# Two 16-bit places per step in one load, and a ring of eight PSUM banks, in a two-layer relational graph network

## The chip, the cores and the metric

The kernel runs on one core of a Trainium2 chip. The metric is the device time of one execution in microseconds (us).

## The reference, cut to what matters

50,000 nodes with 128 channels, 25,000 edges sorted by target, 10 relations. Both layers have the same form:

```python
def _rgcn_layer(x, src, dst, edge_type, w_rel, root, bias):
    N = x.shape[0]
    seg = dst * NUM_REL + edge_type
    xs = x[src]
    sums = jax.ops.segment_sum(xs, seg, num_segments=N * NUM_REL)
    cnt = jax.ops.segment_sum(jnp.ones(seg.shape, x.dtype), seg, num_segments=N * NUM_REL)
    mean = (sums / jnp.maximum(cnt, 1.0)[:, None]).reshape(N, NUM_REL, -1)
    return jnp.einsum('nrd,rdo->no', mean, w_rel) + x @ root + bias
...
edge_type = jnp.argmax(msg[:, NODE_EMB_DIM:-NODE_EMB_DIM], axis=1).astype(jnp.int32)
h = jax.nn.relu(_rgcn_layer(x, src, dst, edge_type, w_rel1, root1, b1))
return _rgcn_layer(h, src, dst, edge_type, w_rel2, root2, b2)
...
h = jnp.maximum(_layernorm(x, axis=-1), 0.0)
x = x + _L0_gnn_ref(h, node_vec, edge_weight, edge_attr_42, ...)
```

## The kernel before, in words

The kernel first multiplies and then sums. A layer has two stages.

**Products.** The edges are sorted by relation into tiles of 128 rows, and each tile is multiplied by its relation's 128x128 weights; each tile of 128 nodes is multiplied by the root weights. Eight tiles are an item. TensorE turns an item with `turn` (L1161) and multiplies it with `product` (L1175); ScalarE or VectorE takes the results out of PSUM. The four PSUM tensors `Td[0:2]` and `Md[0:2]`, of one bank (512 columns of f32) each, serve the turned rows and the products. Edge products go to a table in DRAM (`slots1`, `slots2`), node products stay in SBUF (`acc`, 30 groups of 1,024 nodes) or go to DRAM and come back later. In layer 1 VectorE computes, between the items, the tables that the second stage runs on (`step_tiles` to `step_weights`, L858 to L956).

**Sums.** The edge products are fetched again in the order of their target nodes: 196 tiles of 128 edges (`NT`), each by one indirect DMA from GpSimd (L566), in groups of eight, into the four-deep ring `eg`. 391 blocks of 128 nodes (`NB`) lie along the other axis. A walk over both axes, sorted, has 586 steps (`WALK`): each step adds one edge tile to one node block with one matmul, `one_hot.T @ eg`, where VectorE makes the 128x128 `one_hot` from the table of places (L987), four steps (a "quad") at a time, in a ring of 12. 147 quads (`QUADS`) make 49 units (`UNITS`) of three quads. Which edge tile and which node block a step has depends on the data: the addresses of its operands come from registers of TensorE's sequencer.

The node blocks are summed in PSUM: `sums` is one tensor of four banks, `G[0..3]`, and bank m (four node blocks) has the place `m % 4`. ScalarE copies the node products of a bank from `acc` into PSUM (`cleared`, L1099), TensorE adds the edge tiles with `start=False`, and ScalarE copies the bank back into `acc` (`summed`, L1109). `cleared(i)` waits until bank i-4 has been summed. SyncE then stores the group.

What orders the work around the change:

- TensorE's queue, `adds` (L1272 to L1290). At the head of each unit, two registers are loaded from SBUF (`value_load` of `need` and `clear`, L1277, L1278), and TensorE waits for so many groups fetched (`ready`) and so many banks filled (`clear`). In each quad one 32-bit word is loaded (`tile_at`, L1283). It holds the four tiles' places, 5 bits each, shifted left by 7; each step takes its place out of it by shift and mask (`at`, L1286), and the place in PSUM from the step's number less the tile's place (`to`, L1287). The quad waits for its four one-hots (`hot`).
- VectorE makes the one-hots of quad q when quad q-3 has been added (L985).
- GpSimd fetches a group when the last step of the group four before it has been added (L611).
- ScalarE's queue, `sums_of` (L1112): four times `cleared`, then `summed(i)` and `cleared(i+4)` by turns, 98 banks (`BANKS`). `summed` reads from a table (`done_at`, L1105) how many quads must have been added.
- Four matmuls of the identity with 512 columns (L1268), `start=True`, fill the four banks once before layer 1's sums. They leave PSUM in the state in which matmuls with `start=False` add to what ScalarE has put there. ScalarE waits for them (`bits`, L1121).

Of the kernel before, what the change touches and what calls it, by code (L numbers as in the profile page):

```python
# [3 lines left out]

F32, I32, BF16 = mybir.dt.float32, mybir.dt.int32, mybir.dt.bfloat16
ALU, ACT, AX = mybir.AluOpType, mybir.ActivationFunctionType, mybir.AxisListType

P = 128
# [38 lines left out]
O_RING = 12  # L47
X_RING = 5
SORT_RING = 8
SORT_W = 340  # L50
# [62 lines left out]
def wait(eng, sem, value):  # L113

    if value > 0:
        eng.wait_ge(sem, value)
# [27 lines left out]
def build(nc, x, src, dst, attr, w_rel1, root1, b1, w_rel2, root2, b2, out):  # L144
    ctx = ExitStack()
    with ctx:
        def sb(name, shape, dt=F32):
            return ctx.enter_context(nc.sbuf_tensor(name, shape, dt))
# [95 lines left out]
        starts = sb("starts", [1, 2], I32)  # L244
        tile_at = sb("tile_at", [1, QUADS], I32)
        clear_up, clear_down = sb("clear_up", [1, UNITS], I32), sb("clear_down", [1, UNITS], I32)
# [7 lines left out]

        ps = [ctx.enter_context(nc.psum_tensor(f"bank{n}", [P, HC], F32)) for n in range(4)]
        Td, Md = ps[0:2], ps[2:4]
        sums = ctx.enter_context(nc.psum_tensor("sums", [P, 4 * HC], F32))
        G = [sums[:, q * HC:(q + 1) * HC] for q in range(4)]

# [387 lines left out]
        def _(dve):  # L647
# [248 lines left out]
            def step_places():  # L896

                o = slice(0, 1)
                quads = lambda v: v[o].rearrange("p (q k) -> p q k", k=4)
                units = lambda v: v[o].rearrange("p (u n) -> p u n", n=12)  # L900
# [3 lines left out]
                own.done(V.tensor_copy(row_c[o], row_b[o]))  # L904
                a, c = quads(row_a), quads(row_c)
                own.done(V.scalar_tensor_tensor(c[:, :, 0], c[:, :, 1], 32.0, c[:, :, 0], ALU.mult, ALU.add))
                own.done(V.scalar_tensor_tensor(c[:, :, 0], c[:, :, 2], 1024.0, c[:, :, 0], ALU.mult, ALU.add))
                own.done(V.scalar_tensor_tensor(tile_at[:, :], c[:, :, 3], 32768.0, c[:, :, 0], ALU.mult, ALU.add))
                V.tensor_scalar(tile_at[:, :], tile_at[:, :], 7, None, ALU.logical_shift_left)
                V.tensor_copy(need_up[:, :], units(row_a)[:, :, 11])  # L910
# [120 lines left out]
        def _(act):  # L1031
# [52 lines left out]
            def cleared(layer, i):  # L1084

                if i >= BANKS:
                    return
                m = bank_of(layer, i)
                g = m // 2
                if layer == 0 and g < NS or layer == 1 and g >= HELD:  # L1090
                    items, evac = ((ITEMS1, "evac"), (ITEMS2, "evac2"))[layer]
                    for h in range(2):
                        act.wait_ge(S[evac][h], at_nodes(items, g) + 1)
                elif layer == 0:
                    act.wait_ge(S["back1"][g % 2], 16 * ((g - NS) // 2 + 1))
                else:
                    act.wait_ge(S["back2"][g % 2], 16 * ((HELD - 1 - g) // 2 + 1))
                wait(act, S["summed"][layer], i - 3)
                A.activation(G[m % 4], four_blocks(m), ACT.Copy).then_inc(S["clear"][layer], 1)  # L1099

            def summed(layer, i, word):
# [6 lines left out]
                alone(act, S["act_ticks"])  # L1108
                A.activation(four_blocks(m), G[m % 4], ACT.Copy).then_inc(S["summed"][layer], 1)  # L1109
                return word  # L1110

            def sums_of(layer):  # L1112
                for i in range(4):
                    cleared(layer, i)
                word = None
                for i in range(BANKS):
                    word = summed(layer, i, word)
                    cleared(layer, i + 4)

            act.wait_ge(S["tables"], 1)  # L1120
            act.wait_ge(S["bits"], 1)  # L1121
            sums_of(0)


# [15 lines left out]
        def _(pe):  # L1140
# [121 lines left out]
            items1(SWITCH[6] + 1, len(ITEMS1))  # L1262

            pe.wait_ge(S["tables"], 1)
            for q in range(4):
                ins = T.matmul(G[q], ident[:, :], w_all[:, 0:HC], start=True, stop=True)  # L1268
            ins.then_inc(S["bits"], 1)


            def adds(layer, q):  # L1272
                sq = q if layer == 0 else QUADS - 1 - q
                if q % 3 == 0:
# [7 lines left out]
                    alone(pe, S["pe_ticks"])  # L1282
                word = pe.value_load(tile_at[0:1, sq:sq + 1], min_val=0, max_val=(1 << 27) - 1)  # L1283
                pe.wait_ge(S["hot"][layer], q + 1)
                for k, b, step in quad_steps(layer, q):
                    at = (word >> (5 * (k if layer == 0 else 3 - k))) & (31 * C)  # L1286
                    to = ((step % 16 + 32) * C - at) & (15 * C)  # L1287
                    ins = T.matmul(sums[:, bass.ds(to, C)], one_hot[:, b, :], eg_flat[:, bass.ds(at, C)],  # L1288
                                   start=False, stop=False, skip_group_check=True)
                ins.then_inc(S["added"][layer], 1)  # L1290

            for q in range(QUADS):
                adds(0, q)


# [25 lines left out]
            for n in range(len(ITEMS2)):  # L1321
                turn2(n + 1)
                times2(n)

            for q in range(QUADS):
                adds(1, q)
# [24 lines left out]
```

## Time and profile before

| | us |
|---|---|
| median of three executions | 2000.85 (1997.25 to 2000.97) |
| the profiled execution, its own time | 2001.48 |
| its span, first to last instruction | 1999.7 |
| TensorE busy, its weight loads busy | 1438.5, 1119.1 |
| VectorE, ScalarE, GpSimd busy | 918.7, 656.4, 845.6 |
| layer 1 sums, first to last step | 506 to 1084 |
| layer 2 sums, first to last step | 1404 to 1995 |

Rows of a group of instructions read: line, engine, operation, output tile <- input tiles, count, busy time and mean duration, idle time of the engine before them and what ended it. PE is TensorE, PEld its weight loads, PEq or PEldq its sequencer; DVE is VectorE, ACT is ScalarE, POOL is GpSimd, SP is SyncE. One f32 matmul stands as two MATMUL records and two LDWEIGHTS records. "issue" is idle time in which the engine waited for nothing that the profile shows. PEclk is TensorE's granted clock as a share of 2.4 GHz.

### The profile page before, as it was taken

Reading aid. Unit: us, or ns where it says so; the run is one execution under the profiler, and the core shown is the slowest. Engines: PE = TensorE matmul, PEld = TensorE weight load, DVE = VectorE, ACT = ScalarE, POOL = GpSimd, SP = SyncE. Lnnn points to the kernel's source line nnn. Section 1 sums busy time; section 2 is a strip of 40 time slices with the busy share of each in tenths; the row PEclk is TensorE's granted clock in tenths of the full one; section 3 lists DMA queues with packets and bytes.
Section 4 is the critical chain, followed back from the end, with each engine's and each line's share of the span. In section 5 each row is a group of like instructions: output and inputs, shape, how many; then the busy total and the mean of one; then the engine's idle time right before and its main releaser. Section 6 shows DMA issues by size and latency. Waiting matters only on the chain.

```text
span 1999.7 us, 32617 instructions
## 1 busy us (share of the span) xinstructions
PE 1438.5 (72%) x6382; PEld 1119.1 (56%) x6382; DVE 918.7 (46%) x3215; ACT 656.4 (33%) x1565; POOL 845.6 (42%) x810
## 2 busy tenths in 40 slices
PE   0786678778777777777776888776677766676676
PEld 0556568667454555455555887776445544444444
DVE  7989999678222222222222565444222222222222
ACT  0776469669222112211121333222121112111111
POOL 1228878773433243333301777770723333333310
PEclk9987789889555555555555999888555555555555
DMA  6014568553233332221113667895334332222211
GB/s 173 1 38 141 162 206 265 158 156 104 89 106 117 116 112 67 65 75 64 64 48 95 189 207 219 274 322 193 104 113 121 93 110 74 64 64 64 64 53 53
DMA packets 211335, 240.03 MB, mean 120 GB/s; under 512 B 19119, under 2 KB 173161, under 8 KB 210921
## 3 DMA queue, kind: packets, MB, share of 16 engines
q1 hardware_dynamic: 185832, 185.99, 29.2%
q0 software_dynamic: 25344, 51.96, 10.2%
q8 instruction: 95, 1.56, 0.3%
q14 instruction: 64, 0.52, 0.1%
HBM read 139.20 MB, written 98.68 MB: 119 GB/s over the span
## 4 chain that ended last, share of the span: by engine, by line
PE 50%; issue 16%; POOL 15%; DVE 8%; DMA 4%; ACT 4%; SPq 1%; ACTq 0%; DVEq 0%; POOLq 0%
PE sums L1288 42%; POOL eg L566 15%; PE sums L1153 3%; DMA xr<-pre 3%; PE bank L1175 3%; DVE one_hot L987 2%; ACT sums L1099 2%; ACT acc L1109 2%; DVE st L759 1%; PE bank L1161 1%; SPq L385 1%; DMA eg<-in_x,src_all 1%; DVE mv L766 1%; DVE eg L736 0%; ACT acc L1066 0%
## 5 line engine op out<-in xcount | busy, mean ns | idle before, releaser
L1288 PE MATMUL sums<-eg,one_hot 128*128 x2344 | 844.0, 498 | 342.2 <-issue 200.4
L1288 PEld LDWEIGHTS sums<-eg,one_hot 128*128 128x128 f32 x2344 | 587.2, 311 | 599.4 <-issue 586.2
L987 DVE TENSOR_SCALAR one_hot<-n_no,near,inv 128x128 f32<-128x128 f32 x1172 | 327.7, 349 | 848.8 <-PE sums L1288 848.8
L566 POOL DMA_INDIRECT eg<-slots,place x392 | 373.7, 953 | 745.0 <-PE sums L1288 560.6
L1175 PE MATMUL bank<-w_all,dT 128*128 128x128 f32 (+1 forms) x2400 | 369.8, 309 | 90.7 <-ACT acc L1066 35.0
L1109 ACT ACTIVATE acc<-sums 128x512 f32<-128x512 f32 x196 | 117.0, 597 | 938.6 <-PE sums L1288 938.6
L1175 PEld LDWEIGHTS bank<-w_all,dT 128*128 128x128 f32 x2400 | 336.2, 210 | 120.1 <-issue 106.9
L566 POOL DMA_INDIRECT eg<-in_x,src_all x200 | 251.2, 1256 | 132.2 <-DVE src_all L742 70.8
L566 POOL DMA_INDIRECT eg<-pre,src_pre x200 | 201.4, 1007 | 141.2 <-DMA pre<-acc 80.5
L1129 ACT ACTIVATE dT<-bank,b1c 128x512 f32<-128x512 f32 x150 | 96.1, 684 | 202.8 <-PE bank L1161 201.3
L1099 ACT ACTIVATE sums<-acc 128x512 f32<-128x512 f32 x196 | 117.4, 601 | 23.4 <-issue 2.3
L1066 ACT ACTIVATE outr<-bank,rs 128x128 f32<-128x128 f32 x360 | 100.6, 394 | 10.1 <-PE bank L1175 8.5
L1161 PE MATMUL bank<-w_all,xr 128*128 128x128 f32 x544 | 81.2, 299 | 27.4 <-DMA xr<-pre 20.6
L1038 ACT ACTIVATE eg<-acc 128x209 bf16<-128x209 f32 x196 | 71.7, 457 | 58.3 <-DVE acc L725 44.6
L1153 PE MATMUL sums<-eg 128*128 128x209 bf16 (+1 forms) x392 | 72.0, 324 | 24.7 <-DVE eg L737 21.0
L1051 ACT ACTIVATE dT<-bank 128x512 f32<-128x512 f32 x150 | 86.2, 659 | 3.4 <-PE bank L1161 3.2
L1161 PEld LDWEIGHTS bank<-w_all,xr 128*128 128x128 f32 x544 | 69.6, 155 | 30.3 <-DMA xr<-pre 22.3
L759 DVE BATCH_NORM_STATS2 st<-xr 128x6 f32<-128x128 f32 x392 | 80.2, 278 | 0.0
L1161 PE MATMUL bank<-w_all,eg 128*128 128x128 f32 x416 | 59.4, 290 | 23.3 <-DMA eg<-pre,src_pre 23.3
L1153 PEld LDWEIGHTS sums<-eg 128*128 128x128 bf16 (+1 forms) x392 | 49.1, 148 | 47.3 <-DVE eg L737 26.7
L1001 DVE TENSOR_TENSOR xr<-xr,w_all 128x1024 f32<-128x1024 f32 x49 | 59.7, 1218 | 17.7 <-DMA xr<-in_x 17.6
L1066 ACT ACTIVATE acc<-bank,rs 128x128 f32<-128x128 f32 x240 | 65.8, 408 | 1.7 <-PE bank L1175 1.6
(196 smaller groups left out, 687.9 us busy)
## 6 DMA issues: line engine op xcount, KB each, us to landing
xr<-in_x SPq DMA_DIRECT2D x96, 512.0 KB
slots<-outr SPq DMA_DIRECT2D x52, 512.0 KB, 3.2
pre<-acc SPq DMA_DIRECT2D x49, 512.0 KB, 2.8
out_rows<-acc SPq DMA_DIRECT2D x48, 512.0 KB, 3.3
pre<-outr SPq DMA_DIRECT2D x19, 512.0 KB, 3.7
acc<-pre SPq DMA_DIRECT2D x19, 512.0 KB, 4.2
xr<-pre SPq DMA_DIRECT2D x19, 512.0 KB, 7.8
spill<-outr SPq DMA_DIRECT2D x19, 512.0 KB
```

Source lines behind the costliest of these rows:

```text
L566: pool.indirect_dma_start(eg[:, e % 4, k, :], None, table, bass.IndirectOffsetOnAxis(ap=rows[:, K * e + k:K * e + k + 1], axis=0)).then_in ...
L759: ins = V.bn_stats(st[:, k, :], rows_of(n)[:, k, :])
L987: ins = V.tensor_scalar(one_hot[:, b, :], n_no[:, :], near[:, step:step + 1], inv[:, step:step + 1], ALU.is_equal, ALU.mult)
L1051: A.activation(dT[:, n % 2, h * HC:(h + 1) * HC], Td[h][:, :], ACT.Relu).then_inc(S["hT"][h], 1)
L1066: ins = A.activation(to[:, HT * h + k, :], Md[h][:, k * C:(k + 1) * C], ACT.Copy, scale=rs[:, n % 4, HT * h + k:HT * h + k + 1])
L1099: A.activation(G[m % 4], four_blocks(m), ACT.Copy).then_inc(S["clear"][layer], 1)
L1109: A.activation(four_blocks(m), G[m % 4], ACT.Copy).then_inc(S["summed"][layer], 1)
L1129: A.activation(dT[:, n % 2, h * HC:(h + 1) * HC], Td[h][:, :], ACT.Relu, bias=b1c[:, :]).then_inc(S["hT2"][h], 1)
L1153: ins = T.matmul(G[0][:, 0:TILES + 1], lanes, sort_tiles(j), start=j == 0 and v == 0, stop=j == J - 1 and v == len(planes) - 1)
L1161: ins = T.transpose(Td[h][:, k * P:(k + 1) * P], rows[:, HT * h + k, :], ident[:, :])
L1175: ins = T.matmul(Md[h][:, k * C:(k + 1) * C], dT[:, n % 2, (HT * h + k) * P:(HT * h + k + 1) * P], weights, start=True, stop=True)
L1288: ins = T.matmul(sums[:, bass.ds(to, C)], one_hot[:, b, :], eg_flat[:, bass.ds(at, C)], start=False, stop=False, skip_group_check=True)
```

## The change

A table `step_at` of two 16-bit integers for each step replaces `tile_at`: the column of its edge tile in `eg` and the column of its node block in `sums`, both ready to be used as addresses. One load fetches the eight integers of a quad into eight registers, and without a run-time check of their bounds. `sums` has all eight banks; bank m lies at `m % 8`. `Td` and `Md`, which were tensors of their own, are now its first four banks. So TensorE has to wait for the products' last readers before each layer's sums (`added_to`), fills eight banks then, in both layers, and waits for all sums of layer 1 before it turns layer 2's first rows.

```diff
@@ build
-        tile_at = sb("tile_at", [1, QUADS], I32)
+
+        step_at = sb("step_at", [1, STEPS, 2], I16)
...
-        ps = [ctx.enter_context(nc.psum_tensor(f"bank{n}", [P, HC], F32)) for n in range(4)]
-        Td, Md = ps[0:2], ps[2:4]
-        sums = ctx.enter_context(nc.psum_tensor("sums", [P, 4 * HC], F32))
-        G = [sums[:, q * HC:(q + 1) * HC] for q in range(4)]
+        sums = ctx.enter_context(nc.psum_tensor("sums", [P, RING * HC], F32))
+        bank = [sums[:, q * HC:(q + 1) * HC] for q in range(RING)]
+        Td, Md, G = bank[0:2], bank[2:4], bank[4:8]
@@ VectorE, step_places
-                a, c = quads(row_a), quads(row_c)
-                own.done(V.scalar_tensor_tensor(c[:, :, 0], c[:, :, 1], 32.0, c[:, :, 0], ALU.mult, ALU.add))
-                own.done(V.scalar_tensor_tensor(c[:, :, 0], c[:, :, 2], 1024.0, c[:, :, 0], ALU.mult, ALU.add))
-                own.done(V.scalar_tensor_tensor(tile_at[:, :], c[:, :, 3], 32768.0, c[:, :, 0], ALU.mult, ALU.add))
-                V.tensor_scalar(tile_at[:, :], tile_at[:, :], 7, None, ALU.logical_shift_left)
+                V.tensor_scalar(step_at[:, :, 0], row_c[o], float(C), None, ALU.mult)
+                own.done(V.tensor_copy(row_b[o], b_of[o]))
+                own.done(V.tensor_scalar(row_b[o], row_b[o], 4 * RING - 1, None, ALU.bitwise_and))
+                own.done(V.tensor_copy(row_c[o], row_b[o]))
+                V.tensor_scalar(step_at[:, :, 1], row_c[o], float(C), None, ALU.mult)
@@ ScalarE
-                wait(act, S["summed"][layer], i - 3)
-                A.activation(G[m % 4], four_blocks(m), ACT.Copy).then_inc(S["clear"][layer], 1)
+                wait(act, S["summed"][layer], i - RING + 1)
+                A.activation(bank[m % RING], four_blocks(m), ACT.Copy).then_inc(S["clear"][layer], 1)
...
             def sums_of(layer):
-                for i in range(4):
+                act.wait_ge(S["bits"], layer + 1)
+                for i in range(RING):
                     cleared(layer, i)
                 word = None
                 for i in range(BANKS):
                     word = summed(layer, i, word)
-                    cleared(layer, i + 4)
+                    cleared(layer, i + RING)
@@ TensorE
-            pe.wait_ge(S["tables"], 1)
-            for q in range(4):
-                ins = T.matmul(G[q], ident[:, :], w_all[:, 0:HC], start=True, stop=True)
-            ins.then_inc(S["bits"], 1)
+            def added_to(turned, left, n):
+                for h in range(2):
+                    pe.wait_ge(S[turned][h], n)
+                    pe.wait_ge(S[left][h], n)
+                for q in range(RING):
+                    ins = T.matmul(bank[q], ident[:, :], w_all[:, 0:HC], start=True, stop=True)
+                ins.then_inc(S["bits"], 1)
...
-                word = pe.value_load(tile_at[0:1, sq:sq + 1], min_val=0, max_val=(1 << 27) - 1)
+                _, at = nc.values_load_multi_w_load_instructions(
+                    step_at[0:1, 4 * sq:4 * sq + 4, :].rearrange("p s v -> p (s v)"), engines=[mybir.EngineType.PE],
+                    min_val=0, max_val=(4 * RING - 1) * C, skip_runtime_bounds_check_because="places modulo 32")
                 pe.wait_ge(S["hot"][layer], q + 1)
                 for k, b, step in quad_steps(layer, q):
-                    at = (word >> (5 * (k if layer == 0 else 3 - k))) & (31 * C)
-                    to = ((step % 16 + 32) * C - at) & (15 * C)
-                    ins = T.matmul(sums[:, bass.ds(to, C)], one_hot[:, b, :], eg_flat[:, bass.ds(at, C)],
+                    v = 2 * (step % 4)
+                    ins = T.matmul(sums[:, bass.ds(at[v + 1], C)], one_hot[:, b, :], eg_flat[:, bass.ds(at[v], C)],
                                    start=False, stop=False, skip_group_check=True)
...
+            pe.wait_ge(S["tables"], 1)
+            added_to("hT", "evac", len(ITEMS1))
             for q in range(QUADS):
                 adds(0, q)
+            pe.wait_ge(S["summed"][0], BANKS)
...
+            added_to("hT2", "evac2", len(ITEMS2))
             for q in range(QUADS):
                 adds(1, q)
```

## Rows read from the trace of the kernel before

**Rows 1.** The page, granted clock in tenths of 2.4 GHz, 40 slices.

```profile
PEclk9987789889555555555555999888555555555555
```

**Rows 2.** The page, the chain that ended last, by line.

```profile
PE sums L1288 42%; POOL eg L566 15%; PE sums L1153 3%; DMA xr<-pre 3%; PE bank L1175 3%; DVE one_hot L987 2%; ACT sums L1099 2%; ACT acc L1109 2%; DVE st L759 1%; PE bank L1161 1%; SPq L385 1%; DMA eg<-in_x,src_all 1%; DVE mv L766 1%; DVE eg L736 0%; ACT acc L1066 0%
```

**Rows 3.** Line 1288: operation, count, ns min/median/max, first and last start.

```profile
L1288 PEldq ALU_OP  x4394: 32/36/48, 505.6 to 1994.3; - x200
L1288 PEldq FUSED_REGOPS  x2344: 37/37/47, 505.7 to 1994.4; - x196
L1288 PEldq MOVE  x1172: 29/29/33, 505.8 to 1994.1; - x196
```

**Rows 4.** Timeline, PEld, two steps: start, us, what, [idle before <- releaser].

```profile
601.19 0.50 PEld L1288 LDWEIGHTS sums<-eg,one_hot 128*128 128x128 f32 x2 [2.37 <-issue]
601.91 0.50 PEld L1288 LDWEIGHTS sums<-eg,one_hot 128*128 128x128 f32 x2 [0.22 <-issue]
```

**Rows 5.** Timeline, PE, 600 to 626 us: three quads of layer 1.

```profile
604.73 2.93 PE L1288 MATMUL sums<-eg,one_hot 128*128 x8 [0.60 <-issue]
608.17 2.96 PE L1288 MATMUL sums<-eg,one_hot 128*128 x8 [0.51 <-issue]
613.21 2.94 PE L1288 MATMUL sums<-eg,one_hot 128*128 x8 [2.09 <-ACT sums L1099]
```

**Rows 6.** Line 1283, the load of a quad's word, layer 2.

```profile
L1283 PEldq TENSOR_LOAD <-tile_at x147: 294/304/912, 1402.5 to 1990.8; - x147
L1283 PEldq FUSED_REGOPS  x147: 146/151/151, 1402.9 to 1991.5; - x147
```

**Rows 7.** Windows: busy of PE, PEld, DVE, ACT, POOL; PEclk; DMA.

```profile
354.70:361.50 6.80, 5.16 (x24) 5.17 (x25) 6.77 (x36) 6.09 (x21) 5.55 (x5) 0.50 0.27 74
...
506.00:1084.00 578.00, 428.41 (x1171) 292.80 (x1171) 160.38 (x574) 114.43 (x191) 167.33 (x177) 0.50 0.25 82
1404.00:1995.00 591.00, 414.33 (x1172) 293.73 (x1172) 161.41 (x576) 114.45 (x191) 178.65 (x189) 0.50 0.29 81
```

**Rows 8.** Timeline, PE, products at the low clock (357 to 359.3 us).

```profile
356.71 2.98 PE L1175 MATMUL bank<-w_all,dT 128*128 x13
```

**Rows 9.** Line 1175, 1383.8 to 1387 us, eight products at the full clock.

```profile
L1175 PE MATMUL bank<-w_all,dT x16: 275/324/372, 1383.9 to 1386.5; 128*128 x16
L1175 PEldq ALU_OP  x13: 32/36/36, 1383.9 to 1386.1; - x13
L1175 PEldq FUSED_REGOPS  x8: 55/55/60, 1383.8 to 1386.2; - x8
```

**Rows 10.** Timeline, GpSimd's fetches: layer 1's first, and a long one.

```profile
479.29 0.94 POOL L566 DMA_INDIRECT eg<-slots,place  x1 [32.39 <-DMA slots<-outr]
...
486.52 1.95 POOL L566 DMA_INDIRECT eg<-slots,place  x1 [0.30 <-issue]
```

**Rows 11.** Layer 1's sums: groups of GpSimd and ScalarE, timeline of VectorE.

```profile
L566 POOL DMA_INDIRECT eg<-slots,place x177 | 167.3, 945 | 335.5 <-PE sums L1288 286.4 <-issue 49.1
...
L1109 ACT ACTIVATE acc<-sums 128x512 f32<-128x512 f32 x97 | 57.9, 597 | 453.1 <-PE sums L1288 453.1
...
604.16 1.12 DVE L987 TENSOR_SCALAR one_hot<-n_no,near,inv 128x128 f32<-128x128 f32 x4 [3.89 <-PE sums L1288]
```

**Rows 12.** Timeline, the start of layer 1's sums.

```profile
498.71 2.18 ACT L1066 ACTIVATE acc<-bank,rs 128x128 f32<-128x128 f32 x8 [0.34 <-PE bank L1175]
...
499.48 3.60 PE L1268 MATMUL sums<-w_all 128*128 128x512 f32 x8
```

**Rows 13.** Timeline, PE, layer 2's first rows turned.

```profile
1084.56 3.93 PE L1161 MATMUL bank<-w_all,acc 128*128 128x128 f32 x16
```

**Rows 14.** Timeline, the start of layer 2's sums.

```profile
1395.02 0.94 POOL L566 DMA_INDIRECT eg<-slots,place  x1 [43.88 <-DMA slots<-outr]
...
1403.83 1.41 PE L1288 MATMUL sums<-eg,one_hot 128*128 x4 [13.02 <-issue]
```

**Rows 15.** Line 904, VectorE, a row of 588 integers turned to floats.

```profile
L904 DVE CAST acc<-acc x1: 700/700/700, 256.7 to 256.7; 1x588 f32<-1x588 int32 x1
```

More of the change, by code:

```diff
@@ L3 @@
 from contextlib import ExitStack, nullcontext
-F32, I32, BF16 = mybir.dt.float32, mybir.dt.int32, mybir.dt.bfloat16
+F32, I32, I16, BF16 = mybir.dt.float32, mybir.dt.int32, mybir.dt.int16, mybir.dt.bfloat16
 ALU, ACT, AX = mybir.AluOpType, mybir.ActivationFunctionType, mybir.AxisListType
@@ L48 @@
 X_RING = 5
+RING = 8
 SORT_RING = 8
@@ L898, in step_places @@
                 o = slice(0, 1)
-                quads = lambda v: v[o].rearrange("p (q k) -> p q k", k=4)
                 units = lambda v: v[o].rearrange("p (u n) -> p u n", n=12)
@@ L1108, in summed @@
                 alone(act, S["act_ticks"])
-                A.activation(four_blocks(m), G[m % 4], ACT.Copy).then_inc(S["summed"][layer], 1)
+                A.activation(four_blocks(m), bank[m % RING], ACT.Copy).then_inc(S["summed"][layer], 1)
                 return word
             def sums_of(layer):
-                for i in range(4):
+                act.wait_ge(S["bits"], layer + 1)
+                for i in range(RING):
                     cleared(layer, i)
@@ L1117, in sums_of @@
                     word = summed(layer, i, word)
-                    cleared(layer, i + 4)
+                    cleared(layer, i + RING)
             act.wait_ge(S["tables"], 1)
-            act.wait_ge(S["bits"], 1)
             sums_of(0)
```

## The prediction

> **What bounds the kernel now.** The chain that ended last puts 42% of the span on one line, TensorE's steps of the sums [rows 2]. They run from 505.6 to 1084.4 us and from 1403.8 to 1995 us, 1,170 of 2,000 us [rows 3, 7, 13, 14]. In both stretches every other engine is idle most of the time: of layer 1's 578 us VectorE works 160, ScalarE 114, GpSimd 167, the DMA engines 25% [rows 7]. TensorE's own records cover 428 of the 578, so it looks busy but not full.
>
> What holds it is seen between two steps. Weight loads of one quad start 0.72 us apart [rows 4]. The same f32 matmul in the product stage, at the same granted clock of 0.50 (1.2 GHz), has records (2.98 - 0.42) / 12 = 0.213 us apart, so 0.427 us a step [rows 7, 8]. The array could take steps at 0.43 us and gets them at 0.72. In between TensorE's sequencer does register arithmetic: 4,394 ALU operations, 2,344 fused ones and 1,172 moves for 1,172 steps, 6.75 each [rows 3]. Their durations are only 29 to 37 ns, but (0.72 - 0.05 for issuing the matmul) / 7 makes 0.095 us from one to the next. Rows 9 check this at the full clock: eight products with 13 ALU and 8 fused operations recorded start over 2.6 us, 0.35 each, where only some 2.7 such operations stand in a step.
>
> Between quads comes the load of the word: 0.30 us, then 0.15 us of fused checks, then an assertion [rows 6]. A quad takes 3.44 us (604.73 to 608.17). The quad at a unit's head takes 5.04, so the unit's own two loads and waits cost 1.60 us [rows 5]. The profile names ScalarE's `clear` as the releaser of that gap, but I read the gap as sequencer work: two loads at 0.64 us with their checks and two semaphore instructions fill it, and ScalarE itself waits 453 us for TensorE [rows 11]. A unit is 578.8 / 49 = 11.81 us in layer 1 and 591.5 / 49 = 12.07 in layer 2. In layer 2 some loads take up to 0.91 us [rows 6].
>
> **The change, part by part.** *The step.* Shift, mask, move, subtract and mask go. What is left per step is a multiply and an add for each of two addresses. The trace shows that two such members fuse into one operation (37 ns) and three or four into one of 55 ns [rows 3, 9]. Either both addresses fuse: 0.115 + 0.045 = 0.16 us a step; or each has its own operation: 2 x 0.095 + 0.045 = 0.235. Not shown is what a load of eight costs. Below it is a load of one, 0.36 us from start to next instruction (0.30 + 0.06); above, eight single loads, 8 x 0.30 = 2.4 us. I take 0.40, as it is still one instruction. The checks (0.15 + 0.02 + twice 0.06) go.
>
> *The unit.* Sequencer: 3 x (0.40 + 4 x 0.16) + 1.60 = 4.72 us, or 3 x (0.40 + 4 x 0.235) + 1.60 = 5.62 us. Array at 1.2 GHz: 12 x 0.427 = 5.12 us. GpSimd: 196 tiles over 49 units are 4 fetches at 0.94 + 0.30 = 1.25 us, 5.0 us [rows 10, 11]. VectorE: three quads at 1.12 us, 3.4 us; ScalarE: two banks, out and in, 4 x 0.6 = 2.4 us [rows 11]. Four limits lie within 0.9 us of each other, where before the sequencer stood at 11.8 and all others under half of it. The sequencer runs ahead of the array (in the product stage it does), so the unit follows the larger one and not their sum. I take 5.25 us, between the array and the slower form of the sequencer.
>
> *Layer 1.* The sums start later. TensorE fills eight banks for four, 3.60 us more, and now begins after ScalarE's last copy, at 500.9 instead of 499.5 [rows 12]. This lies on the path: 5 us. Then 49 x 5.25 = 257 us for 578.8: 317 us saved net. GpSimd began its fetches at 479.3 and has four groups in hand, so it doesn't hold this stage.
>
> *Between the layers.* TensorE waits for ScalarE's last bank before it turns layer 2's rows at 1084.6 [rows 13]: one bank out, 0.6 us, plus the signal; 1 us.
>
> *Layer 2.* The fill of eight banks (7.2 us, from 1391) lies beside the wait for the first fetches (1395.0, first step 1403.8) [rows 14]. Then ScalarE needs 3 banks in, 1.9 us, so the start moves by 2 us at most. 257 + 2 for 591.5: 332 us saved.
>
> *Eight banks.* Costed at nothing in itself. Today's ring hides behind the sequencer's 11.8 us. At 5.25 us a unit that needs two or three banks filled, each after the bank four before it was emptied, would wait with a ring of four; with eight that wait is three units away. What is late next is GpSimd.
>
> *Layer 1's tables.* VectorE drops three operations of 147 numbers and one shift, and does two casts of 588 numbers (0.70 us each [rows 15]) and three scalings: about 1.5 us more. It is hidden, as this stage waits there for GpSimd's fetches from `in_x`; uncovered it is 1.5 us.
>
> *Sum.* 2001.5 (own time) - 317 - 332 + 1 = 1353.5. The own time stands 0.6 above the median of three, so 1353 us.
>
> **A rule weighed against the rows.** In the rows TensorE's clock is 0.50 through both sums, while steps come at 0.72 us with gaps, and near 1.00 through the products, where matmuls follow each other [rows 1, 7]. Whether the new density lifts it is not shown. The Trainium skill ("TensorE: Matmul & The Clock Gate", Part 1) says that the array starts at half rate and that sustained activity releases the full clock, until idleness takes it back. By that rule the stage gets the 2.4 GHz of the second rival below; the sum above keeps the array's price at 1.2 GHz.
>
> **The rivals.** *The clock rises* (18%). For it: the array would be 98% full at 1.2 GHz, as in the products. Against: at 2.4 GHz it would be half idle again and have a gap of some 2 us in every unit. The array then needs half of 5.12 us, and the sequencer's 4.72 or GpSimd's 5.0 bounds. Layer 1, with its lead: 231 + 5 us, saves 342. Layer 2: 196 fetches from 1395 on end at 1640, the last unit at about 1647, saves 347. 2001.5 - 689 + 1 = 1314.
>
> *Addresses stay apart and the load is longer* (12%). 5.62 us a unit plus 0.1 per load is 5.9, layer 2's slow loads make 6.0: 49 x 6.0 = 294 per layer, savings 280 and 295, 1428 us.
>
> *The compiler keeps arithmetic* (10%): the change does not do what it says. If each address takes two unfused operations, a step is 4 x 0.095 + 0.045 = 0.425, a quad 2.1, a unit 7.9: 387 us a layer, 1614 us.
>
> *GpSimd is disturbed* (5%). Fetches of 1.95 us stand beside VectorE's work in the product stage [rows 10]. If all were such, 4 x 2.25 = 9.0 us a unit, 441 us a layer: 1722 us. Against it: 177 fetches beside one-hots average 945 ns [rows 11].
>
> *The load of eight pays for each value* (3%, the slower side). Its place is L1283, once a quad. At 0.64 us for each value, as today's load with its checks, it is 5.1 us, the unit 3 x (5.1 + 0.64) + 1.6 = 18.8 us for 11.9, and the kernel slower by 98 x 6.9 + 8, 2680 us. It decides from 2.8 us a load on (3.44 less the steps' 0.64). Against it: one instruction, one record.
>
> **How the numbers follow.** The forecast, units of 5.05 to 5.6 us, gives 1335 to 1390 and has 52%. With the rising clock below and the longer load above, 82% lie between 1305 and 1430: the lower end leaves 9 us under the fastest case, the upper one is the 6.0 us unit. About 0.2% (4 us) is what a measurement of this kernel can tell from no change. Of the remaining 18%, 15 are still much faster and 3 slower; a load near 2.8 us, which would leave the time the same, has 1%, taken from these. So faster 0.96, the same 0.01, slower 0.03.
>
> **What would show it.** At L1288 ALU operations and moves vanish; one or two fused operations stand per step. L1283's load is one record a quad of about 0.3 to 0.4 us, with no fused check behind it. Records of the steps lie 0.21 us apart (array at 1.2 GHz) or in bursts with a gap at the unit's head (sequencer). Layer 1's sums last some 260 us and layer 2's some 260. GpSimd's wait for the steps, 286 us in layer 1 [rows 11], shrinks to a few tens. The fill of banks has sixteen records twice, and layer 1's first step comes at about 511. Wrong would be a load over 1 us, more than two register operations a step, or TensorE waiting on `ready` or `clear` for microseconds in every unit.

## The result, and the profile after

The changed kernel takes **1831.66 us** (median of three, 1831.57 to 1834.41) against 2000.85: a ratio of 0.916, 95% interval 0.914 to 0.919. The forecast was 1353 us with a range from 1305 to 1430. The direction was right, and only a quarter of the forecast gain came.

The page, granted clock and the chain that ended last, in the changed kernel, answer to [rows 1, 2]:

```profile
PEclk9997889988955666655655899988855555555555
...
PE sums L1292 32%; POOL eg L567 7%; DVE one_hot L987 4%; DMA xr<-pre 3%; PE sums L1175 2%; ACT sums L1099 2%; ACT acc L1109 2%; PE sums L1161 1%; PE sums L1271 0%; DVE outr L1017 0%; DMA eg<-pre,src_pre 0%; DMA pre<-acc 0%; SPq L370 0%; SPq L484 0%; DMA eg<-slots,place 0%
```

The steps still head the chain, with 32% for 42%, and the clock of the sums still stands near the low level. The two lines that the change wrote, the load of a quad's eight integers (L1286) and the step (L1292), each with ns min/median/max, answer to [rows 3, 6]:

```profile
L1286 PEldq TENSOR_LOAD <-step_at x294: 1914/1924/3442, 510.8 to 1819.9; - x147
```

```profile
L1292 PE MATMUL sums<-eg,one_hot x2344: 274/421/578, 512.9 to 1825.0; 128*128 x196
L1292 PEldq FUSED_REGOPS  x1172: 55/55/65, 512.8 to 1823.6; - x196
its engine sat idle before it (us, times) until:
  issue: 777.0, 520
  DVE one_hot L987: 116.2, 62
```

The register arithmetic went as foreseen. Of 4,394 ALU operations, 2,344 fused ones and 1,172 moves, 1,172 fused operations are left, one a step. They start 0.133 us apart. But the load takes 1.92 us where 0.40 was put, and 294 of them take 566 us by their median alone.

Three quads on PE, for [rows 5]:

```profile
603.74 2.07 PE L1292 MATMUL sums<-eg,one_hot 128*128 x8 [3.33 <-issue]
606.27 2.07 PE L1292 MATMUL sums<-eg,one_hot 128*128 x8 [0.46 <-issue]
608.78 1.86 PE L1292 MATMUL sums<-eg,one_hot 128*128 x8 [0.44 <-issue]
614.00 2.07 PE L1292 MATMUL sums<-eg,one_hot 128*128 x8 [3.36 <-issue]
```

Quads inside a unit start 2.53 us apart (603.74 to 606.27), for 3.44 before. The prediction's own formula, with the measured load and step in it, gives 0.06 + 1.92 + 4 x 0.134 = 2.52. The unit would be 3 x 2.52 + 1.60 = 9.2 us. The stretches of both sums, for [rows 7] (busy us of PE, PEld, VectorE, ScalarE and GpSimd, granted clock, DMA share, GB/s):

```profile
513.00:1003.00 490.00, 292.19 (x1172) 252.73 (x1172) 160.93 (x574) 112.25 (x188) 163.05 (x172) 0.58 0.28 96
1319.00:1825.00 506.00, 298.70 (x1172) 257.05 (x1172) 162.50 (x576) 112.04 (x187) 178.77 (x189) 0.51 0.33 94
```

From first to last step the sums take 489.8 and 506.1 us, where they took 578.1 and 591.0: units of 10.0 and 10.3 us. No engine is busy for 60% of either stretch, TensorE included. The missing 0.8 to 1.1 us a unit lie in loads that take longer than their 1.92. Three windows inside layer 1's sums show it. Each lies beside one load: the first beside one that began at 703.06 and took 2.97 us, the second beside one at 706.63 of 1.93, the third beside one at 709.16 of 1.92:

```profile
703.10:706.00 2.90, 0.00 (x0) 0.00 (x0) 0.90 (x4) 1.06 (x2) 0.39 (x1) 0.98 0.60 213
706.70:708.50 1.80, 1.58 (x8) 1.28 (x7) 0.18 (x1) 0.00 (x0) 0.00 (x0) 0.50 0.53 218
709.20:711.00 1.80, 1.60 (x8) 1.30 (x7) 0.40 (x2) 0.08 (x1) 0.00 (x0) 0.50 0.00 0
```

The DMA engines were 60% busy in the first, 53% in the second and idle in the third, so traffic alone doesn't tell a long load from a short one. SyncE had issued a store out of SBUF at 703.59 (`pre<-acc`, 2.8 us to its landing in the median) and a transfer into SBUF at 704.01 (`acc<-pre`, 4.1 us). The long load lies beside the store, and the second window has the other one alone; e8 below tells the two apart. About a third of all loads (48 and 53 of 147 in each layer) take over 2.2 us, and by all their records the loads last 322 us in layer 1 and 337 in layer 2, where 147 x 1.925 would be 283.

The edges of the stages, for [rows 12, 14], from the timelines of PE and GpSimd:

```profile
501.80 7.11 PE L1271 MATMUL sums<-w_all 128*128 128x512 f32 x16 [1.38 <-ACT acc L1066]
512.92 1.43 PE L1292 MATMUL sums<-eg,one_hot 128*128 x5 [4.01 <-ACT sums L1099]
...
1309.57 0.95 POOL L567 DMA_INDIRECT eg<-slots,place  x1 [33.85 <-DMA slots<-outr]
...
1318.89 1.21 PE L1292 MATMUL sums<-eg,one_hot 128*128 x4 [5.55 <-issue]
```

The fill of eight banks lasts 7.11 us for 3.60, and layer 1's first step comes at 512.9 instead of 506.2. In layer 2 GpSimd's first fetch leads the first step by 9.3 us, for 8.8 before: the fill is hidden there. The account against the profiled spans closes: 88.3 + 84.9 saved in the sums, 6.7 lost ahead of them, 3.3 won between them (316.2 us for 319.5 from the start of layer 1's last step to layer 2's first), 169.8 of 1999.7 - 1829.8 = 169.9.

### The profile page after: what moved, and what is told of

The parts are those of the page before. It is cut to its first block, busy times and chain, and to the rows that moved or that the text cites. A ratio compares the mean times of both kernels' runs of the same rounds, so it can differ in the third digit from the quotient of the medians.

```text
span 1829.8 us, 25345 instructions
## 1 busy us (share of the span) xinstructions
PE 1195.9 (65%) x6406; PEld 1044.2 (57%) x6406; DVE 920.8 (50%) x3216; ACT 655.8 (36%) x1565; POOL 851.7 (47%) x810
## 4 chain that ended last, share of the span: by engine, by line
PE 35%; issue 16%; POOL 7%; DVE 5%; ACT 4%; DMA 4%; SPq 0%; ACTq 0%; DVEq 0%; POOLq 0%
PE sums L1292 32%; POOL eg L567 7%; DVE one_hot L987 4%; DMA xr<-pre 3%; PE sums L1175 2%; ACT sums L1099 2%; ACT acc L1109 2%; PE sums L1161 1%; PE sums L1271 0%; DVE outr L1017 0%; DMA eg<-pre,src_pre 0%; DMA pre<-acc 0%; SPq L370 0%; SPq L484 0%; DMA eg<-slots,place 0%
## 5 line engine op out<-in xcount | busy, mean ns | idle before, releaser
L1292 PE MATMUL sums<-eg,one_hot 128*128 x2344 | 591.6, 432 | 414.7 <-issue 279.7
L1292 PEld LDWEIGHTS sums<-eg,one_hot 128*128 128x128 f32 x2344 | 510.1, 321 | 497.3 <-issue 497.3
L1175 PE MATMUL sums<-w_all,dT 128*128 128x128 f32 (+1 forms) x2400 | 370.2, 309 | 87.5 <-ACT acc L1066 35.3
L1175 PEld LDWEIGHTS sums<-w_all,dT 128*128 128x128 f32 x2400 | 335.7, 209 | 117.3 <-issue 104.2
L1129 ACT ACTIVATE dT<-sums,b1c 128x512 f32<-128x512 f32 x150 | 95.6, 684 | 199.4 <-PE sums L1161 199.3
L1066 ACT ACTIVATE outr<-sums,rs 128x128 f32<-128x128 f32 x360 | 100.4, 389 | 7.9 <-PE sums L1175 6.3
L1161 PE MATMUL sums<-w_all,xr 128*128 128x128 f32 x544 | 77.8, 290 | 24.2 <-DMA xr<-pre 17.4
L1051 ACT ACTIVATE dT<-sums 128x512 f32<-128x512 f32 x150 | 85.8, 656 | 3.2 <-PE sums L1161 3.0
L1161 PEld LDWEIGHTS sums<-w_all,xr 128*128 128x128 f32 x544 | 67.2, 151 | 26.7 <-DMA xr<-pre 18.9
L1161 PE MATMUL sums<-w_all,eg 128*128 128x128 f32 x416 | 61.1, 295 | 26.7 <-DMA eg<-pre,src_pre 26.7
```

What stands on the lines that cost most here:

```text
L1051: A.activation(dT[:, n % 2, h * HC:(h + 1) * HC], Td[h][:, :], ACT.Relu).then_inc(S["hT"][h], 1)
L1066: ins = A.activation(to[:, HT * h + k, :], Md[h][:, k * C:(k + 1) * C], ACT.Copy, scale=rs[:, n % 4, HT * h + k:HT * h + k + 1])
L1129: A.activation(dT[:, n % 2, h * HC:(h + 1) * HC], Td[h][:, :], ACT.Relu, bias=b1c[:, :]).then_inc(S["hT2"][h], 1)
L1161: ins = T.transpose(Td[h][:, k * P:(k + 1) * P], rows[:, HT * h + k, :], ident[:, :])
L1175: ins = T.matmul(Md[h][:, k * C:(k + 1) * C], dT[:, n % 2, (HT * h + k) * P:(HT * h + k + 1) * P], weights, start=True, stop=True)
L1292: ins = T.matmul(sums[:, bass.ds(at[v + 1], C)], one_hot[:, b, :], eg_flat[:, bass.ds(at[v], C)], start=False, stop=False, skip_group_chec ...
```

## The experiments

The theory after the result: the load pays for each value that it fetches, some 0.24 us, or for something that goes with the values' type. The rivals: a flat price for a load with more than one value, the ring of banks, and the DMA traffic. What the runs gave, as medians and, from one profile of each, as the time from first to last step of the sums:

| run | kernel us | ratio to before, 95% | layer 1, 2 sums |
|---|---|---|---|
| the change | 1831.7 | 0.914 to 0.919 | 490, 506 |
| e1, two loads of four | 1859.7 | 0.927 to 0.932 | 502, 525 |
| e2, 32-bit table | 1447.8 | 0.721 to 0.725 | 288, 326 |
| e3, eight banks alone | 2003.9 | 1.000 to 1.003 | 578, 591 |
| e4, load of eight alone | 1828.2 | 0.910 to 0.918 | 490, 508 |
| e5, 32-bit, twelve one-hots | 1414.2 | 0.704 to 0.710 | 281, 302 |
| e6, and short heads | 1392.2 | 0.694 to 0.697 | 273, 286 |
| e7, 32-bit, four banks | 1448.0 | 0.721 to 0.725 | 291, 327 |
| e8, fewer output stores | 1776.2 | 0.884 to 0.890 | 490, 454 |
| e9, e6 with four banks | 1390.1 | 0.693 to 0.696 | 280, 286 |
| e10, e6 again | 1392.1 | 0.693 to 0.697 | 271, 284 |
| e11, 32-bit, two loads of four | 1472.1 (one run) | | 308, 332 |
| e12, pairs in 32-bit words | 1476.8 | 0.737 to 0.742 | 311, 327 |

**e1. The eight integers in two loads of four.**

```diff
-                _, at = nc.values_load_multi_w_load_instructions(
-                    step_at[0:1, 4 * sq:4 * sq + 4, :].rearrange("p s v -> p (s v)"), ...
+                at = []
+                for s in range(0, 4, 2):
+                    _, some = nc.values_load_multi_w_load_instructions(
+                        step_at[0:1, 4 * sq + s:4 * sq + s + 2, :].rearrange("p s v -> p (s v)"), ...
+                    at += some
```

> The changed kernel's load of eight 16-bit places took 1.92 us, not the 0.40 of the prediction. Here it is two loads of four 16-bit values each, all else as changed. Theory A, each value has its price (1.92 / 8 = 0.24 us): the two loads take about 0.96 us each, a quad stays at 2.5 to 2.6 us, the kernel at 1830 to 1860 us. Theory B, a load of more than one value has a fixed price of 1.9 us: the two take 3.9 us, a quad 4.5, and the kernel is slower than before the change, near 2400 us. Theory C, the price lies in the 16-bit type but per load: as B.

```profile
L1288 PEldq TENSOR_LOAD <-step_at x586: 980/987/2239, 510.8 to 1850.8; - x196
```

Twice 0.987 is 1.97 for 1.92: four values cost half of eight. The price lies on the values, not on the load as such. The kernel is 28 us slower, 0.1 us for each of 294 second loads.

**e2. The same change with a 32-bit table.** It takes twice the bytes, so the ring of one-hots goes from twelve to eight to make room.

```diff
-O_RING = 12
+O_RING = 8
-        step_at = sb("step_at", [1, STEPS, 2], I16)
+        step_at = sb("step_at", [1, STEPS, 2], I32)
-                wait(dve, S["added"][layer], q - 2)
+                wait(dve, S["added"][layer], q - 1)
```

> The table holds 32-bit integers, eight in one load. To make room in SBUF the ring of one-hots is cut from 12 to 8, so that VectorE waits for quad q-2 instead of q-3. Theory A (each value its price, whatever its width): a load of 1.9 us, the kernel at 1830 to 1870 us. Theory C (the 16-bit type is what costs): a load of 0.35 to 0.5 us, a unit of 5.2 to 6 us, layer sums of 260 to 300 us each, the kernel at 1370 to 1450 us, as the prediction had it.

```profile
L1286 PEldq TENSOR_LOAD <-step_at x294: 585/592/1935, 513.7 to 1441.8; - x147
```

The same eight values take 0.59 us as 32-bit integers. VectorE's shorter ring can't be what shortens the load, and by e5 it costs time. The kernel falls to 1447.8 us, 384 below the change as it stands. So the type decides, and the values' number only within the type.

**e3. Eight banks alone, with the word and its arithmetic as before; e4. The load of eight alone, with four banks.** e3 is the kernel before with the ring, the shared PSUM tensor and both fills of the change. e4 is the changed kernel with these undone.

```diff
+RING = 8
-                    to = ((step % 16 + 32) * C - at) & (15 * C)
+                    to = ((step % 32 + 64) * C - at) & (31 * C)
...
-                A.activation(G[m % 4], four_blocks(m), ACT.Copy).then_inc(S["clear"][layer], 1)
+                A.activation(bank[m % RING], four_blocks(m), ACT.Copy).then_inc(S["clear"][layer], 1)
```

> Only the ring of eight banks of the change, with the 32-bit word and the register arithmetic of before. Theory: at 11.8 us a unit no step waits for a bank, so the banks give nothing and cost the later start: +5 to +10 us, 2005 to 2011 us. Rival: the 124 us that the profile of before puts down to ScalarE's filling of the banks were waits; they go, and the kernel takes 1880 to 1900 us.

> Only the load of eight 16-bit places, with a ring of four banks as before (they lie behind the four of the products, so no product bank is shared). Theory: at 10 us a unit four banks still do, and the later start of layer 1's sums is saved: 1820 to 1830 us against 1831.7. Rival: at this pace the ring of four makes TensorE wait about 2 us in every unit, 98 times: 1900 us or more, and the eight banks were needed.

The ring alone costs about 2 us (2003.9 beside 2002.0, ratio 1.0001 to 1.0031), at the edge of what can be told from nothing; 2005 to 2011 had been expected. In its profile layer 1's sums begin 7.3 us later (513.5 for 506.2), and the stretch between the layers is as much shorter, 311.7 us for 319.0 from the end of one sum to the start of the next. Without the ring the change is as fast (1828.2 beside 1831.7, the intervals overlap). So the whole gain comes from the load and the arithmetic that it replaces. In e3's waits ScalarE is still named for 125 us of TensorE's idle time, in 57 gaps, although it has four more banks in hand:

```profile
PE sums L1292 <- ACT sums L1100: 125.2, 57, 5.1
```

That bears out the prediction's reading of [rows 5]: the gap at a unit's head is sequencer work, and the name is that of the last semaphore seen.

**e5. The 32-bit table moved into `w_all`, and twelve one-hots again.** After layer 1's last edge product partition 0 of the relation weights is free, and VectorE copies the table there.

```diff
-        step_at = sb("step_at", [1, STEPS, 2], I16)
+        step_at = w_all[0:1, 0:2 * STEPS].bitcast(I32).rearrange("p (s v) -> p s v", v=2)
+        made_at = attr_words[0:1, J * ATTR - 2 * STEPS:J * ATTR].bitcast(I32).rearrange("p (s v) -> p s v", v=2)
...
+            dve.wait_ge(S["M"][1], at_edges(ITEMS1, EG - 1) + 1)
+            V.tensor_copy(step_at, made_at).then_inc(S["steps_in"], 1)
...
```

> As the run with one load of eight 32-bit places, but with the ring of twelve one-hots of before: the table lies where layer 1's weights were, once they have been used. Theory: in the ring of eight VectorE's one-hots were late (TensorE waits for them there); with twelve the sequencer bounds, 3 x (0.59 + 0.06 + 0.54) + 1.60 = 5.2 us a unit and some 0.3 for loads that meet SyncE's stores: 265 to 280 us a layer, 1380 to 1410 us. Rival: GpSimd's fetches and the long loads set the pace, and the ring does nothing: 1440 to 1450 us.

1414.2 us, 34 below e2 and a little above the 1380 to 1410 expected. This is the change as described, at a price of 0.59 us for its load, and it lies inside the range of the prediction, though not by the prediction's sum: its units are longer than 5.25 us, and the clock has risen.

**e6. e5, and the two checked loads at a unit's head as one load of two 32-bit values.** `smax` keeps the two registers at 1 or more in place of the checks.

```diff
-                    groups = pe.value_load(need[0:1, u:u + 1], min_val=1, max_val=AG)
-                    fours = pe.value_load(clear[0:1, u:u + 1], min_val=1, max_val=BANKS)
+                    _, (groups, fours) = nc.values_load_multi_w_load_instructions(
+                        heads[0:1, layer, u, :], engines=[mybir.EngineType.PE], min_val=0, max_val=BANKS, ...
+                    groups, fours = smax(groups, 1), smax(fours, 1)
...
```

> As the run with twelve one-hots, and a unit's two numbers come in one load of two 32-bit values without fused checks, two register operations bound them. Theory of the sequencer: the head costs 0.65 us instead of 1.60, the unit's sequencer time falls to 4.3 us and GpSimd's 5.0 us a unit bound: 15 to 40 us less than that run, 1350 to 1380 us. Rival: the sequencer is not what bounds there any more, then no difference.

1392.2 us, another 22 less, and above the 1350 to 1380 expected. Both sums of e6, as windows, and its fetches:

```profile
513.00:787.00 274.00, 190.19 (x1174) 166.36 (x1173) 161.82 (x574) 112.82 (x191) 164.46 (x173) 0.89 0.51 172
1101.00:1389.00 288.00, 192.10 (x1171) 170.62 (x1169) 162.99 (x576) 111.49 (x188) 179.39 (x189) 0.87 0.56 167
```

```profile
607.11 0.94 POOL L570 DMA_INDIRECT eg<-slots,place  x1 [0.31 <-issue]
608.36 0.94 POOL L570 DMA_INDIRECT eg<-slots,place  x1 [0.30 <-issue]
609.60 0.94 POOL L570 DMA_INDIRECT eg<-slots,place  x1 [0.30 <-issue]
```

In these stretches fetches follow each other every 1.25 us. 196 of them are 245 us, of 273 and 286, so GpSimd is near its limit. It is not what is late, though. The fetches and the steps of layer 1 in e6, each with its first and last start:

```profile
L570 POOL DMA_INDIRECT eg<-slots,place x196: 938/944/2204, 480.1 to 750.4; - x196
```

```profile
L1300 PE MATMUL sums<-eg,one_hot x1172: 274/275/577, 511.6 to 784.2; 128*128 x196
```

The last fetch begins 34 us, six units, before the last step. Counted at four tiles a unit, 22 to 25 tiles have been fetched beyond those used at the head of each of this layer's units but the last five, where the ring `eg` holds 32. In layer 2 the lead grows from 6 tiles to 26 by the middle. What holds the unit at 5.6 and 5.8 us stays open: for TensorE's idle time the profile names VectorE's one-hots with 91 us, in 72 gaps, and nothing that it shows with 294.

**e7. e2 with four banks; e9. e6 with four banks; e10. e6 again, beside e9.** The edit of e7 and e9 is e4's; e10 is e6 unchanged.

> As the run with one load of eight 32-bit places and eight one-hots (1447.8 us), but with four banks in the sums. Theory: at this pace a unit does wait for its banks, 1 to 2 us each: 1500 to 1600 us. Rival: the ring of banks is worth nothing at this pace either: 1440 to 1450 us, or a few less by the earlier start.

> As the run with 32-bit places and short heads (1392.2 us), but with four banks in the sums, behind those of the products. Theory, from the three pairs with and without the ring so far (2 us, 4 us and 0 us apart): no step waits for a bank even at 5.6 us a unit, and the earlier start of both layers gives 2 to 8 us: 1384 to 1391 us. Rival: this is the fastest pace yet, where a ring of four does run dry: 1400 to 1450 us.

> The kernel with eight banks and short heads once more, beside the one with four banks on the same chip: 1390 to 1394 us.

At 1448 us a ring of four is as good as one of eight (1448.0 and 1447.8), and at 1390 too (1390.1 and 1392.1). The 1500 to 1600 us expected of e7 were wrong, and its rival was right. ScalarE's filling is named for 42.6 us of TensorE's idle time in layer 1 of e7, and for 43.4 in e2 with its eight banks. In e9 and e10 layer 1's sums take 280 us with four banks and 271 with eight. That may be the first sign of a ring that is too short, but it isn't shown: it is one profile of each, and ScalarE is named there for 12.0 us with four banks, and for 9.6 (e10) and 4.6 (e6) with eight. With eight banks those sums begin 4.6 us later, and 3 us more pass between the layers.

**e8. Layer 2's output stores cut to one partition of 128.** Most of the output is left out, so only its own stage is read.

```diff
-                sp.dma_start(out[base:base + full * P, :].rearrange("(k p) c -> p k c", p=P),
-                             place_of(g)[:, 0:full, :]).then_inc(S["out_st"][k % 4], 16)
+                sp.dma_start(out[base:base + full * P, :].rearrange("(k p) c -> p k c", p=P)[0:1],
+                             place_of(g)[0:1, 0:full, :]).then_inc(S["out_st"][k % 4], 16)
```

> The changed kernel, but in layer 2's sums only the first of 128 partitions of each group is stored (the rest of the output is left out). Theory: a load of eight 16-bit places is eight reads, and those that meet SyncE's stores take 2.4 to 3.4 us instead of 1.92; without the stores nearly all loads of layer 2 take 1.92 us beyond the first 19 units, its sums last 460 to 485 us instead of 506, the kernel 1785 to 1810 us. Rival: the long loads have another cause (ScalarE's bank copies, code loading): layer 2 stays at 500 to 510 us, the kernel at 1830.

Layer 2's loads, first in the changed kernel, then in e8:

```profile
L1286 PEldq TENSOR_LOAD <-step_at x147: 1914/1925/3442, 1316.8 to 1819.9; - x147
```

```profile
L1286 PEldq TENSOR_LOAD <-step_at x147: 1915/1924/2028, 1318.1 to 1770.6; - x147
```

The long loads are gone (3,442 to 2,028 ns at most). Layer 2's sums take 52 us less, more than the 21 to 46 expected, and its loads last 285 us in all for 337, the same 52. Layer 1, whose stores stay, keeps its 490. So the stores are a second, smaller term on top of the type's. GpSimd's fetches, which go on in e8, don't lengthen the loads, and neither do SyncE's transfers into SBUF: eleven of e8's loads in layer 2 lie beside packets of SyncE's queue that keep the DMA engines over half busy (`acc<-spill`), and they take 1.92 to 1.96 us.

**e11. The 32-bit table in two loads of four.** The edit is e1's on e2.

> The 32-bit places of a quad in two loads of four, with eight one-hots (one load of eight: 0.59 us, 1447.8 us). A load of one took 0.30 us and one of eight 0.59, 0.041 for each further value. Theory, a straight line: a load of four takes 0.42 us, two of them with the gap 0.90, and the kernel 10 to 60 us longer. Rival: a step somewhere, with four values as cheap as one (0.33 us) and the second four dear; then two loads take 0.72 with the gap and the kernel stays within 15 us.

```profile
L1288 PEldq TENSOR_LOAD <-step_at x586: 325/333/1297, 511.2 to 1462.6; - x196
```

Four 32-bit values take 0.33 us, eight 0.59, and the one value of [rows 6] takes 0.30. Two values, the heads of e6, take more than four (the median of both layers; in layer 2 alone, beside the stores, it is 1.24 us):

```profile
L1286 PEldq TENSOR_LOAD <-heads x98: 537/546/1758, 502.0 to 1379.3; - x98
```

One price fits all six kinds: some 0.24 to 0.26 us for each fetch and 0.05 to 0.1 for the load, where a fetch brings one value, or four if they are 32-bit and together. That makes one fetch for one and for four 32-bit values (0.30, 0.33), two for two and for eight (0.55, 0.59), four and eight for 16-bit ones (0.99, 1.92). This is worked out from the durations, not seen in a record. The load came out as the rival had it (0.33 us, not 0.42), but the kernel, in a single run, takes 24 us more than e2, where the rival had 15 at most.

**e12. The change's own 16-bit table, read as four 32-bit words.** Both places of a step lie in one word, and the sequencer takes them apart.

```diff
+        step_pair = step_at[:, :, :].rearrange("p s v -> p (s v)").bitcast(I32)
-                    step_at[0:1, 4 * sq:4 * sq + 4, :].rearrange("p s v -> p (s v)"), engines=[mybir.EngineType.PE],
+                    step_pair[0:1, 4 * sq:4 * sq + 4], engines=[mybir.EngineType.PE],
...
+                    at, to = pair[step % 4] & ((4 * RING - 1) * C), pair[step % 4] >> 16
```

> The changed kernel with its own table of 16-bit places in memory, loaded as four 32-bit words per quad (both places of a step in one word), each taken apart with one mask and one shift on TensorE's sequencer. Theory (the type that the load reads decides, not what lies in memory): the load lasts 0.33 us, as four 32-bit words did. A step needs two ALU operations and a fused one, 2 x 0.095 + 0.115 + 0.045 = 0.35 us, the quad 0.06 + 0.33 + 4 x 0.35 = 1.79, the unit 3 x 1.79 + 1.60 = 7.0, 343 us a layer and a few us for long loads: 1530 to 1560 us. Rival (the memory's layout decides): the load stays near 1.9 us, the unit is 11.6 us, and the kernel takes about 1980 us. Second rival (the mask and shift fuse with the address arithmetic, so a step is 0.16 us): as fast as the kernel with one load of eight 32-bit values, 1450 us or less.

The load and the step's operations, ns min/median/max:

```profile
L1287 PEldq TENSOR_LOAD <-step_at x294: 328/334/1151, 509.4 to 1458.8; - x147
```

```profile
L1293 PEldq ALU_OP  x1172: 32/32/32, 509.8 to 1460.0; - x196
L1293 PEldq FUSED_REGOPS  x1172: 80/84/108, 509.9 to 1460.1; - x196
```

The same bytes in the same place are fetched in 0.33 us instead of 1.92. The number of values, four for eight, doesn't explain it, since four 16-bit ones take 0.99 (e1). That settles it: what costs is that the load reads 16-bit values, not the table, its place or its bytes. The theory's size was missed on the good side, 1476.8 us for 1530 to 1560, towards the second rival. Only one operation a step stays apart; the rest of mask, shift and address arithmetic fuses into one record of 84 ns, and a step takes 0.255 us, not 0.35. This version takes no SBUF beyond the change's.

## Why the prediction was wrong

Point by point, by its own steps:

- **What bounds the kernel** (register arithmetic of the sequencer, [rows 3 to 6]): right. e4, which puts the load in its place and leaves the banks as they were, has the whole gain.
- **The step**: right. Both addresses fuse into one operation, 0.134 us where 0.16 was taken.
- **The load of eight at 0.40 us: the step that failed.** The prediction chose it "as it is still one instruction", near the lower of its bounds, 0.36 and 2.4 us; no row showed it. It measured 1.92, or 2.2 and 2.3 on average in the two layers with those that met stores. The sum for the sequencer holds with this number in it. With 0.06 to the next instruction, the load is 1.9 us longer than put, three times a unit, and each of twelve steps is 0.03 us shorter: 4.72 + 5.6 - 0.3 = 10.0 us a unit in layer 1 and 10.3 in layer 2, as measured. The sequencer alone bounds then, and not the array beside it. That is 233 and 249 us more in the two sums than the 257 of each, and the forecast missed by 479; the edges gave a few us back.
- **The range did not hold its own bound.** With 2.4 us a load the formula gives 3 x (0.06 + 2.4 + 0.64) + 1.60 = 10.9 us a unit and about 1910 us. The prediction wrote both ends down and then let its range end at a load 0.1 us longer. The rival that the load pays for each value had 3%, and the right mechanism for 16-bit values (with 32-bit ones it would have been wrong, by e2). It was priced at 0.64 us a value, from a load with its checks in it, which made it a slower kernel; at the 0.30 of the bare load of [rows 6] it would have been the 1910 us case, 78 us from what came and nearer to it than any case that was priced.
- **The unit of 5.25 us** came near for a cheap load, in part by luck: with 0.59 us e5 has 5.7 in layer 1 and 6.2 in layer 2, but at a clock of 0.89 and 0.83, where the array's 5.12 us, from which the 5.25 was taken, is no limit.
- **Starts and edges**: 5 us was put on layer 1's start and 6.7 came; up to 2 on layer 2's, 0.5 came. The one us between the layers can't be told from the 3.3 us by which that stage got shorter.
- **Eight banks at nothing**: right (e3, e4). That a ring of four would wait at 5.25 us a unit was not borne out as far down as the runs go: with four banks e7 has 5.9 and 6.7 us a unit, e9 5.7 and 5.8, and neither is slower than its pair with eight.
- **GpSimd is late next**: not borne out. In the change it waits 418 us for steps, over both layers, so the "few tens" foreseen for one didn't come. In e6 it waits 37 us, as was foreseen for such a pace, and even there its fetches stay ahead of the steps.
- **The clock**: its mean is 0.58 in layer 1 and 0.51 in layer 2, so most steps still run at 1.2 GHz: 76 and 32 of 1,172 matmul records a layer last under 300 ns, where e6 has 794 and 751. A part of the 0.58 comes while the array stands still, as in the window 703.10:706.00, with 0.98 and no matmul. TensorE idles there for 0.45 us between quads and for 3.3 at a unit's head. In the sums of e2, e5 and e6 the clock stands from 0.75 to 0.89. So the condition of the rival with the rising clock came true only where the load was short.

The Trainium skill ("TensorE: Matmul & The Clock Gate", Part 1) says that sustained activity releases the full clock. The 32-bit runs agree, with 0.89 and 0.87 in e6. The change, with its idle time and 0.58 and 0.51, doesn't speak against it.

The Trainium skill ("Runtime: NRT & Kernel Launch", Instruction fetch mechanics) says of register loads from HBM that they take about 200 ns a register, even in bulk. The prediction did not weigh it. By it a load of eight would be an estimated 1.6 us and the unit 8.5. The loads here come from SBUF. The 16-bit ones are near the page's price, with 0.24 us a value; of the 32-bit ones those of one and two values lie above it (0.30 and 0.55), and those of four and eight far below (0.33 and 0.59).

What stays open: that values are fetched one by one, or in fours, is read from prices alone, since a load is one record in every case. What holds the units of e6 at 5.6 us is open too. Whether the fours have to lie on a boundary of 16 bytes wasn't tried. Sixteen 32-bit values or an 8-bit table were not tried.

## What to carry to other kernels

A register load is priced by what it reads: keep the values that TensorE's sequencer needs in 32-bit words and load them in fours, and if they are short, read them packed and take them apart, as e12 does. When a term of a sum has bounds more than a factor of six apart and stands on the path 294 times, the range has to reach its far bound, or the term has to be measured first. Give a rival the price of the bare operation, not that of the operation with everything around it.

## What the runs showed of the hardware

- A load into TensorE's registers from SBUF: 0.99 us for four 16-bit values and 1.92 for eight; 0.30 for one 32-bit value, 0.55 for two, 0.33 for four, 0.59 for eight.
- Such a load becomes longer while SyncE's stores out of SBUF run: up to 3.44 us in the change, and 2.03 at most in the same stage once the stores were cut (e8). SyncE's transfers into SBUF and GpSimd's fetches do not lengthen it (1.92 to 1.96 us beside the former in e8).
- The short kernels meet these stores too. In e2 the two single loads at a unit's head last 60 us in all in layer 2 and 30 in layer 1, which is most of the 38 us between its two sums.
- In the kernel before the loads of the word last 57 us in layer 2 for 44 in layer 1, which is all of the 13 us between its two sums; one takes 0.91 us at most for 0.30 [rows 6]. Two windows of its layer 2, each beside a load of 0.66 and 0.67 us, have the DMA engines at 1.02 and 0.98 (a packet counts whole where it starts, so that the share can pass 1):

```profile
1587.30:1587.90 0.60, 0.60 (x3) 0.36 (x2) 0.00 (x0) 0.00 (x0) 0.29 (x2) 0.50 1.02 278
1599.30:1600.00 0.70, 0.70 (x4) 0.61 (x3) 0.00 (x0) 0.00 (x0) 0.00 (x0) 0.50 0.98 280
```

- Register operations of TensorE's sequencer cost by their number of records: some 0.095 us from one to the next before, where each lasts 29 to 37 ns, 0.134 us for a step with one record of 55 ns in the change, and 0.255 for one with two, of 32 and 84 ns (e12). So fusing is worth more than the operations' own durations tell.

The Trainium skill ("DMA: Bandwidth & Descriptors", Latency and other measured facts) gives a register load a floor of about 600 ns. The loads of one and of four 32-bit values, 0.30 and 0.33 us, lie below it.
